# Mixture that waits per expert and combines on ScalarE and GpSimd, a gated FFN whose first matrix comes in column parts, and expert choice that transposes between z blocks

## The chip, the core and the metric

The program runs on one core of a Trainium2 chip. The metric is the device time of one execution in microseconds. A core has TensorE (PE, matrix products), VectorE (DVE), ScalarE (ACT), GpSimd (POOL) and SyncE (SP), which here only issues transfers. They run independently and wait for each other on semaphores. Before the change the median of three runs is 3298.66 us (3291.81 to 3300.5).

## What is computed

Two layers over 8 sequences of 512 tokens, 512 wide, in float32. Cut to what the change touches:

```python
# layer 0, second half: expert choice. 16 experts choose their tokens, all share one matrix
S = softmax(h @ router_w + router_b)
G, idx = top_k(S.T, k)                      # k = 256 of 4096 tokens per expert
y = scatter_add(G * (h[idx] @ expert_w + expert_b))
# layer 1, first half: its end is a gated feed-forward
h = rmsnorm(x, ffn_norm_w)
gate, value = split(h @ w_up.T)             # 512 -> 2 x 1024
down = (silu(gate) * value) @ w_down.T      # 1024 -> 512
# layer 1, second half: mixture of 8 experts, 2 per token
expert_out = gelu(x @ expert_w[e] + expert_b[e])
combined = g1 * expert_out[e1] + g2 * expert_out[e2]
out = x + gb * (combined @ out_w + out_b)
```

## The kernel before

Activations pass through DRAM in tiles of 128 tokens by 512. There are six parts, one after another, and each begins with a barrier and its own buffers: modulation, the state-space scan, `expert_choice`, `attention`, `gated_ffn` and `mixture`. In each, every engine has a program of its own, written out by hand. `over_pairs` runs a step for each batch (two written out at the start, a loop over pairs, two at the end), `over_tiles` for each of the 32 token tiles. An engine works in its written order: what stands behind a wait waits too. `at_least` is a wait on a semaphore, `hold` a small semaphore step between two waits.

A product in near-float32 accuracy is three products of rounded halves (`three_pass`, lines 773 to 775): each matrix is split into a high part, rounded by ScalarE, and a low part, the remainder, subtracted by VectorE or GpSimd. `WeightParts` does this for weights, part by part through staging buffers: `load` (line 751) on SP, `round_high` (755) on ScalarE, `subtract_low` (760) on GpSimd for every third part, `subtract_low_dve` (766) on VectorE for the others. `wait_all` makes an engine wait for all parts.

`expert_choice`. For each batch VectorE takes the statistics of x (983, 987) and normalises it (996), PE transposes it (1088, 16 transposes in four groups j), ScalarE modulates each group into a high part and a full copy (953, 955), GpSimd subtracts the low part (920). PE then computes the router rows (12 products) and four z blocks of 12 products each, one per 128 tokens, with four small transposes of the logits after the first block (1115). VectorE adds a bias to each z block (1012), and after the fourth computes the probabilities (1016 to 1025). GpSimd multiplies z by the gate (935). PE transposes batch b+1 just before the rows of b. VectorE normalises batch b+2 before the z biases of b.

`gated_ffn`. For each tile: ScalarE sums squares (1946), GpSimd takes the inverse root (1890, 1893), VectorE forms g (2001), PE transposes it (2157), ScalarE and VectorE split it (1951, 2007), PE forms gate and value for two halves of 512 columns (`up`, 24 products a half), ScalarE takes SiLU (1961), and so on to the second matrix (`down`). `w_up` is split in 8 parts (a quarter of the rows by half of the columns), `w_down` in 4. PE transposes the first g, waits for all 12 parts and starts.

`mixture`. Tokens were scattered into one region per expert. VectorE makes a plan (2495 to 2523): which of the 72 slot tiles belongs to which expert and row. SP writes 16 blocks of zeros behind the regions (2350, 2351), eight of them at rows that it must load from the plan (2349). The 16 parts of the expert weights and 2 of the output matrix go through four staging buffers, two of which are the x buffers. PE waits for all of them, then runs 72 tiles: four transposes (2621) and 12 products each. ScalarE rounds (2457), VectorE takes the remainder (2538) and adds the bias (2546), ScalarE takes GELU (2461), SP stores. Then combining, per token tile T: GpSimd gathers the two expert rows of each token with two indirect transfers (2440), into buffers that alternate, so the gather of T waits for the combination of T-2. VectorE multiplies the first rows by their gate (2570) and adds the weighed second (2573, "the combination"). PE transposes (2652), ScalarE rounds (2477), VectorE subtracts (2579), PE projects (12 products). VectorE adds the output bias (2585), multiplies by the modulation (2587) and adds x3 (2590) in buffer `y`, where SP has loaded x3 (2394) and from which it stores the output (2409). `y` has two places, and the load of x3 for T+1 waits for the store of T-1:

```python
def load_x3(T, t):
    at_least(sp, s["x3_in"], T * 16)
    hold(sp, s["pause_sp"])
    at_least(sp, s["stored"], (T - 1) * 16)
```

VectorE's order in step T of combining is: remainder of T+1, combination of T+2, slot copy of T+4, finish of T-1. PE's: transposes of T+1, projection of T. ScalarE's: rounding of T.

## Time and profile before

| | |
|---|---|
| median of 3 runs | 3298.66 us |
| profiled execution, its own time | 3293.93 us |
| its span | 3292.1 us |
| PE busy | 2698.4 us, 82% |
| VectorE busy | 2090.2 us, 63% |
| ScalarE busy | 1657.0 us, 50% |
| GpSimd busy | 1525.5 us, 46% |
| mean granted TensorE clock | 0.915 |

The span is the time from the first to the last instruction. A busy share is an average over parts with different limits, so it must be read by stretch. Expert choice runs from about 970 us of the span, the gated FFN from 2068.66, the mixture from 2813.53; its expert tiles begin at 2877 and combining at 3120. Times in rows of the timeline are counted from the span's start. PE means products, PEld weight loads (which overlap), SPq the transfers issued by SP. A matmul's busy time is longer than the step to the next, since they overlap.

### The profile page before, as it was taken

The numbers are of one execution on the slowest core, as the hardware profiler recorded it, in microseconds if no ns is written. First come the engines' busy times: TensorE is split into PE (matmuls) and PEld (weight loads), VectorE is DVE, ScalarE is ACT, GpSimd is POOL, SyncE is SP. The second block draws the span as 40 slices with busy tenths as digits, with TensorE's granted clock in tenths as the row PEclk, the third lists the DMA queues.
The fourth block names the chain that finished last, engine by engine and source line by source line (L and its number), as shares of the span: only waits on it lengthen the run. The fifth ranks groups of instructions, "written<-read, shape, count | busy, mean of one in ns | idle before, by whom it ended". The sixth has DMA issues, their size and how long they took to land. (4 is left out here: it accounts for less than half of the span.)

```text
span 3292.1 us, 59218 instructions
## 1 busy us (share of the span) xinstructions
PE 2698.4 (82%) x18656; PEld 2202.7 (67%) x18657; DVE 2090.2 (63%) x3414; ACT 1657.0 (50%) x4255; POOL 1525.5 (46%) x1422
## 2 busy tenths in 40 slices
PE   6388888888858925999999998499999998099776
PEld 1277777777755614777777776388888887088655
DVE  2388898898965465888878885244444444344377
ACT  0488777888743203888888888211111111233210
POOL 0289999999975523555555554111222212200043
PEclk9599999999988957999999999799999998599998
DMA  3212221122223212111111110311222221644476
GB/s 155 61 53 81 81 81 61 61 81 69 71 95 104 74 64 64 46 59 40 59 47 46 59 40 17 120 51 52 74 74 74 74 74 58 235 153 162 153 214 198
DMA packets 139777, 283.18 MB, mean 86 GB/s; under 512 B 19360, under 2 KB 20896, under 8 KB 138336
## 3 DMA queue, kind: packets, MB, share of 16 engines
q1 hardware_dynamic: 129264, 246.16, 22.3%
q0 software_dynamic: 10240, 33.56, 3.2%
q8 instruction: 149, 2.44, 0.3%
q14 instruction: 124, 1.02, 0.1%
HBM read 189.03 MB, written 90.64 MB: 85 GB/s over the span
## 5 line engine op out<-in xcount | busy, mean ns | idle before, releaser
L345 POOL TENSOR_TENSOR state_out<-state,c_row 128x512 f32<-128x512 f32 x512 | 656.3, 1314 | 68.2 <-DVE state L516 45.8
L516 DVE TENSOR_TENSOR_SCAN state<-decay,drive_ps 128x512 f32<-128x512 f32 x512 | 599.6, 1205 | 88.3 <-PE drive_ps L643 63.7
L1391 ACT ACTIVATE a_prob<-a_prob,a_top 128x128 f32<-128x128 f32 x1024 | 398.1, 396 | 34.8 <-DVE a_top L1496 34.8
L430 ACT ACTIVATE decay<-delta,a_neg 128x512 f32<-128x512 f32 x512 | 355.3, 715 | 79.6 <-DVE state L516 79.2
L1327 POOL TENSOR_TENSOR a_prob<-a_prob,a_inv 128x512 f32<-128x512 f32 x256 | 276.5, 1095 | 224.8 <-DVE a_inv L1508 224.8
L654 PE MATMUL y_ps<-ssm_ident,state_out 128*128 128x128 f32 x2048 | 317.4, 282 | 50.5 <-POOL state_out L345 40.3
L654 PEld LDWEIGHTS y_ps<-ssm_ident,state_out 128*128 128x128 f32 x2048 | 236.4, 144 | 109.9 <-POOL state_out L345 90.2
L424 ACT ACTIVATE u_times_b<-delta_xT,bT 128x512 f32<-128x512 f32 x320 | 228.0, 713 | 5.9 <-PE drive_ps L645 5.8
L2440 POOL DMA_INDIRECT m_x<-scratch_sorted_y,m_slots x64 | 72.1, 1126 | 326.8 <-DVE m_slots L2563 316.8
L1967 ACT CAST f_a_hi<-f_turned 128x512 fp32r<-128x512 f32 x64 | 34.4, 589 | 375.3 <-PE f_turned L2180 375.3
L645 PE MATMUL drive_ps<-ssm_ident,u_times_b 128*128 128x128 f32 x1280 | 201.6, 283 | 25.5 <-ACT u_times_b L424 13.3
L643 PE MATMUL drive_ps<-diag_b,delta_xT 128*128 128x128 f32 x1536 | 206.3, 278 | 6.3 <-issue 3.9
L1503 DVE TENSOR_TENSOR a_prob<-a_mask,a_score 128x512 f32<-128x512 f32 x256 | 168.3, 678 | 65.1 <-PE a_score L1640 58.5
L1391 ACT ACTIVATION_READ_ACCUMULATOR a_prob<-a_prob,a_top 128x1 f32 x1024 | 198.1, 193 | 0.0
L643 PEld LDWEIGHTS drive_ps<-diag_b,delta_xT 128*128 128x128 f32 x1536 | 188.9, 194 | 9.5 <-issue 4.8
L645 PEld LDWEIGHTS drive_ps<-ssm_ident,u_times_b 128*128 128x128 f32 x1280 | 154.7, 146 | 35.3 <-DVE state L516 15.5
L773 PE MATMUL a_work<-w_qkv_hi,a_g_lo 128*128 128x512 f32 x384 | 161.6, 421 | 12.7 <-PEq L1588 9.2
L1496 DVE TENSOR_REDUCE a_top<-a_prob 128x4 f32<-128x512 f32 x256 | 168.4, 679 | 0.0
L1601 PE MATMUL a_work<-a_ident,a_prob 128*128 128x128 f32 x1024 | 135.6, 276 | 35.8 <-DVEq L1492 27.1
L1890 POOL TENSOR_SCALAR f_small<-f_ssq 128x1 f32<-128x1 f32 x32 | 10.1, 314 | 321.5 <-ACT f_square L1946 321.5
L775 PE MATMUL a_work<-w_qkv_hi,a_g_hi 128*128 128x512 f32 x384 | 156.1, 406 | 0.0
L774 PE MATMUL a_work<-w_qkv_lo,a_g_hi 128*128 128x512 f32 x384 | 154.9, 403 | 0.0
(334 smaller groups left out, 6826.7 us busy)
## 6 DMA issues: line engine op xcount, KB each, us to landing
c_row<-scratch_c_rows SPq DMA_DIRECT2D x128, 256.0 KB, 3.1
m_x<-scratch_sorted_h SPq DMA_DIRECT2D x72, 256.0 KB, 2.6
scratch_sorted_y<-m_y SPq DMA_DIRECT2D x72, 256.0 KB, 2.1
wmod_sb<-in_L_wmod SPq DMA_DIRECT2D x2, 6144.0 KB, 25.0
x_in<-in_x_rows SPq DMA_DIRECT2D x8, 1024.0 KB, 5.7
x_res<-in_x_rows SPq DMA_DIRECT2D x8, 1024.0 KB, 6.3
scratch_x<-x_res SPq DMA_DIRECT2D x8, 1024.0 KB, 5.5
b_x<-scratch_x SPq DMA_DIRECT2D x8, 1024.0 KB, 6.9
```

Of the source, the lines that this page charges most:

```text
L345: nc.gpsimd.tensor_tensor(out_n[:, i % RING], state[:, i % RING], c_row[:, n % 4], ALU.mult).then_inc(s["out_done"], 1)
L424: nc.scalar.mul(u_times_b[:, k % 2, tt], uT[:, par, tt], bT[:, par, tt, n:n + 1]).then_inc(s["scaled_done"], 1)
L430: nc.scalar.activation(decay[:, i % RING], delta[:, par, j], ACT.Exp, scale=a_neg[:, j, n:n + 1]).then_inc(s["decay_done"], 1)
L516: nc.vector.tensor_tensor_scan(state[:, slot], decay[:, slot], drive_ps[bank_of(i)][:], 0.0, ALU.mult, ALU.add).then_inc(s["scan_done"], 1)
L643: last = nc.tensor.matmul(out, uT[:, par, t, cols], diag[:, DIAGONAL.index(n) % 3, t], start=True, stop=True)
L645: last = nc.tensor.transpose(out, u_times_b[:, SCALED.index(n) % 2, t, cols], ident[:])
L654: last = nc.tensor.matmul(y_ps[t][:, j * P:(j + 1) * P], out_n[:, i % RING, t * P:(t + 1) * P], ident[:], start=(i == 0), stop=(i >= UN - ...
L773: nc.tensor.matmul(out, lhs[1], rhs[0], start=start, stop=False)
L1327: nc.gpsimd.tensor_tensor(prob[:, n], prob[:, n], inv[:, n].rearrange("p (a k) -> p a k", k=1).broadcast_to([P, 4, P]), ALU.mult).then_inc ...
L1391: last = nc.scalar.activation(prob[:, n, k], prob[:, n, k], ACT.Exp, scale=-1.0, bias=top[:, n, k:k + 1], accum_out=sums[:, n, k:k + 1])
L1496: nc.vector.tensor_reduce(top[:, n], prob[:, n], AX.X, ALU.min).then_inc(s["top_done"], 1)
L1503: nc.vector.tensor_tensor(prob[:, n], mask[:].rearrange("p (a k) -> p a k", a=1).broadcast_to([P, 4, P]), score_ps[n % 4][:], ALU.subtract ...
```

## The change

*Expert choice.* PE transposes group t of batch b+1 before z block t of b, instead of all four groups before the rows. ScalarE computes the router's logit rows of b before it modulates b+1. VectorE normalises b+2 after the probabilities of b.

*Gated FFN.* `w_up`'s parts are now two of its four row groups by 512 columns, in the order in which PE uses them, and PE waits for each part before its first use (`wait_part`). r1 and x2 of tile 0, the norm weights and the identity are loaded first, the other constants after the first four parts, the modulation rows last. Rounding the first g moves between parts on ScalarE and VectorE.

*Mixture.* The staging buffers are two and no longer x's. Parts 0 to 3 are rounded by ScalarE, with their remainders on VectorE and GpSimd in turn; parts 4 to 17 are loaded, copied and subtracted by GpSimd alone, which counts `expert_ready`. PE waits per tile for its expert's number, which it reads from `tile_needs`. SP writes the fixed zero blocks first and loads the biases after all zero blocks. In combining, x3 has four buffers of its own (the staging ones) and is loaded two tiles ahead; GpSimd multiplies bias and modulation once per batch and adds this to x3; ScalarE weighs the first rows of T+2 before it rounds T; VectorE is left with the combination, the remainder, one multiplication and one addition.

```diff
@@ expert choice: ScalarE, VectorE, PE @@
         def step(b, par, last):
             if last == 0:
                 full_of(0, 0)
+            rows_of(b)
             if last is None or last < BATCH - 1:
                 full_of(b + 1, 1 - par)
-            rows_of(b)
             act.wait_ge(s["sub_done"], b + 1)
...
             if last is None or last < BATCH - 2:
                 front(b + 2, par)
-            if last is None or last < BATCH - 2:
-                norm(b + 2, par)
             at_least(dve, s["z_stored"], (b - 1) * 16)
...
                                     ALU.mult).then_inc(s["prob_done"], 1)
+            if last is None or last < BATCH - 2:
+                norm(b + 2, par)
...
         def step(b, par, last):
             if last == 0:
-                turn(0)
-            if last is None or last < BATCH - 1:
-                turn(b + 1)
+                for j in range(KT):
+                    turn(0, j)
...
             for t in range(TT):
                 tok = slice(t * P, (t + 1) * P)
+                if last is None or last < BATCH - 1:
+                    turn(b + 1, t)
                 at_least(pe, s["z_biased"], b * TT + t - 1)
@@ gated FFN @@
-    for k in range(KT):
-        for cols in (slice(0, INTER), slice(INTER, 2 * INTER)):
-            parts.append((d["w_up"].rearrange("(k p) n -> k p n", p=P)[k][:, cols], up_hi[:, k, cols], up_lo[:, k, cols]))
+    for half in range(2):
+        for base in (0, INTER):
+            cols = slice(base + half * DM, base + (half + 1) * DM)
+            parts += [(up_dram[:, ks, cols], up_hi[:, ks, cols], up_lo[:, ks, cols]) for ks in pairs]
...
+        load(0, 0)
+        sp.dma_start(nw[:], d["ffn_norm_w"].partition_broadcast(P)).then_inc(s["first_in"], 16)
+        sp.dma_start(ident[:], d["ident"]).then_inc(s["first_in"], 16)
+        for c in range(4):
+            weights.load(nc, sp, c)
...
-        load_rep(0, 0)
-        for F in range(3):
+        for F in (1, 2):
             load(F, F)
         for c in range(4, len(parts)):
             weights.load(nc, sp, c)
+        load_rep(0, 0)
...
+        sum_squares(0, 0)
+        for c in range(4):
+            weights.round_high(nc, act, c)
+            if c == 1:
+                g_high(0)
+        sum_squares(1, 1)
+        for c in range(4, len(parts)):
+            weights.round_high(nc, act, c)
         act.wait_ge(s["const_in"], 16 * NCONST)
         nc.scalar.copy(rw_hi[:], rw[:]).then_inc(s["rw_in"], 1)
...
                 for k in range(KT):
+                    if first and k % 2 == 0:
+                        weights.wait_part(pe, 4 * half + 2 * which + k // 2)
                     last = three_pass(nc, out[:], (g_hi[:, k], g_lo[:, k]), (up_hi[:, k, cols], up_lo[:, k, cols]),
...
         turn_g(0)
-        weights.wait_all(pe)
-        pe.wait_ge(s["rw_in"], 2)
@@ mixture @@
-    stage = [m.sb(f"moe_stage{i}", [P, 2 * DM]) for i in range(2)] + [x[:, 2 * i:2 * i + 2].rearrange("p a n -> p (a n)") for i in range(2)]
-    weights = WeightParts(m, "moe", parts, stage, every=3)
+    stage = [m.sb(f"moe_stage{i}", [P, 2, DM]) for i in range(2)]
+    SHARED = 4
+    x3 = [stage[i][:, k] for i in range(2) for k in range(2)]
...
+        load_part(0)
+        load_part(1)
+        sp.wait_ge(s["zero_set"], 1)
+        for e in range(EXPERTS):
+            sp.dma_start(d["sorted_h"][EXPERTS * REGION + e * P:EXPERTS * REGION + (e + 1) * P], zero).then_inc(s["zeroed"], 16)
+        sp.wait_ge(s["plan_done"], 1)
+        for e in range(EXPERTS):
+            row = sp.value_load(end_row[0:1, e:e + 1], min_val=e * REGION, max_val=e * REGION + TOKENS)
+            sp.dma_start(d["sorted_h"][bass.ds(row, P)], zero).then_inc(s["zeroed"], 16)
         sp.dma_start(bias[:], d["expert_b"].rearrange("e n -> (e n)").partition_broadcast(P)
                      .rearrange("p (e n) -> p e n", e=EXPERTS)).then_inc(s["bias_in"], 16)
+        load_part(2)
+        load_part(3)
...
         def load_x3(T, t):
             at_least(sp, s["x3_in"], T * 16)
             hold(sp, s["pause_sp"])
-            at_least(sp, s["stored"], (T - 1) * 16)
-            hold(sp, s["pause_sp"])
-            sp.dma_start(y[:, t % 2], x3_dram[T]).then_inc(s["x3_in"], 16)
+            at_least(sp, s["out_done"], T - 3)
+            hold(sp, s["pause_sp"])
+            sp.dma_start(x3[t], x3_dram[T]).then_inc(s["x3_in"], 16)
...
-                if edge is None or edge < TILES - 1:
-                    load_x3(T + 1, (t + 1) % TT)
+                if edge is None or edge < TILES - 2:
+                    load_x3(T + 2, (t + 2) % TT)
...
+        for c in range(SHARED, SHARED + 2):
+            load_next(c)
+        for c in range(SHARED, len(parts)):
+            pool.wait_ge(part_in[c], 16)
+            nc.gpsimd.tensor_copy(parts[c][1], stage[c % 2][:]).then_inc(s["pool_high"], 1)
+            pool.wait_ge(s["pool_high"], c - SHARED + 1)
+            low_part(c)
+            pool.wait_ge(s["pool_low"], lows_by_pool(c))
+            if c + 2 < len(parts):
+                load_next(c + 2)
+            if c % 2 and c < 2 * EXPERTS:
+                pool.sem_inc(s["expert_ready"], 1)
...
+        def add_ob(T, t, b):
+            pool.wait_ge(s["x3_in"], (T + 1) * 16)
+            pool.wait_ge(s["ob_gated"], b + 1)
+            nc.gpsimd.tensor_tensor(x3[t], x3[t], gated_ob[:], ALU.add).then_inc(s["x3_done"], 1)
...
+        def weigh_first(T, t, b):
+            act.wait_ge(s[f"rows0_in{t % 2}"], (2 * b + t // 2 + 1) * 16)
+            act.wait_ge(s["gates_done"], 3)
+            nc.scalar.mul(x[:, t % 2], x[:, t % 2], gates[:, 0, bass.ds(T, 1)]).then_inc(s["first"], 1)
+
+        for T in range(2):
+            weigh_first(T, T, 0)
+
+        def token_step(T, t, b, edge):
+            if edge is None or edge < TILES - 2:
+                weigh_first(T + 2, (t + 2) % TT, b + (t + 2) // TT)
+            c_high(T, t)
...
         def combine(T, t, b):
-            half = 2 * b + t // 2 + 1
-            for choice in range(2):
-                dve.wait_ge(s[f"rows{choice}_in{t % 2}"], half * 16)
-            at_least(dve, s["combined"], T)
-            nc.vector.tensor_scalar(x[:, t % 2], x[:, t % 2], gates[:, 0, bass.ds(T, 1)], None, ALU.mult).then_inc(s["first"], 1)
+            dve.wait_ge(s[f"rows1_in{t % 2}"], (2 * b + t // 2 + 1) * 16)
             dve.wait_ge(s["first"], T + 1)
...
-            nc.vector.tensor_tensor(total[:], e_ps[t][:], ob, ALU.add).then_inc(s["out_a"], 1)
+            nc.vector.tensor_tensor(total[:, t % 2], e_ps[t][:], rep[:, par], ALU.mult).then_inc(s["out_a"], 1)
             dve.wait_ge(s["out_a"], T + 1)
-            nc.vector.tensor_tensor(total[:], total[:], rep[:, par], ALU.mult).then_inc(s["out_b"], 1)
-            dve.wait_ge(s["out_b"], T + 1)
-            dve.wait_ge(s["x3_in"], (T + 1) * 16)
-            nc.vector.tensor_tensor(y[:, t % 2], y[:, t % 2], total[:], ALU.add).then_inc(s["out_done"], 1)
+            dve.wait_ge(s["x3_done"], T + 1)
+            at_least(dve, s["stored"], (T - 1) * 16)
+            nc.vector.tensor_tensor(y[:, t % 2], x3[t], total[:, t % 2], ALU.add).then_inc(s["out_done"], 1)
...
         def expert_product(j, t):
...
-            expert = pe.value_load(tile_expert[0:1, bass.ds(j, 1)], min_val=0, max_val=EXPERTS - 1)
+            needs = pe.value_load(tile_needs[0:1, bass.ds(j, 1)], min_val=1, max_val=EXPERTS)
+            pe.wait_ge(s["expert_ready"], needs)
+            hold(pe, s["pause_pe"])
+            expert = needs - 1
```

ScalarE in the combining stage, before (`m_turn0` and `m_turn1` are the two PSUM buffers of the transposed combination, `m_x_hi` its rounded part):

```order
L2461 ACTIVATE m_y<-m_y 128x512 x3
L2477 CAST m_x_hi<-m_turn0 128x512
L2477 CAST m_x_hi<-m_turn1 128x512
L2477 CAST m_x_hi<-m_turn0 128x512
L2477 CAST m_x_hi<-m_turn1 128x512
```

and now (`m_x` holds the gathered rows, `m_gates` the gates):

```order
L2543 ACTIVATE m_y<-m_y 128x512 x3
L2564 ACTIVATE m_x<-m_x,m_gates 128x512 x3
L2559 CAST m_x_hi<-m_turn0 128x512
L2564 ACTIVATE m_x<-m_x,m_gates 128x512
L2559 CAST m_x_hi<-m_turn1 128x512
L2564 ACTIVATE m_x<-m_x,m_gates 128x512
L2559 CAST m_x_hi<-m_turn0 128x512
```

Three weighings now stand ahead of the first rounding, and one between any two.

VectorE in expert choice, one batch of it, before (`b_xn` is the normalised x, `b_z` a z block with its bias, `b_prob` the probabilities):

```order
L983 BN_STATS b_stats<-b_x 128x6 x4
L987 BN_AGGR b_mv<-b_stats 128x2 x4
L991 COPY b_mod<-mod_cols 128x32
L996 TENSOR_SCALAR b_xn<-b_x,b_mv,b_rstd 128x512 x4
L1012 TENSOR_TENSOR b_z<-b_z_ps,b_eb 128x512 x4
L1016 TENSOR_REDUCE b_top<-b_logit_ps 128x4
L1018 TENSOR_TENSOR b_logit<-b_logit_ps,b_top 128x64
L1021 TENSOR_REDUCE b_total<-b_logit 128x4
L1023 RECIPROCAL b_inv<-b_total 128x4
L1025 TENSOR_TENSOR b_prob<-b_logit,b_inv 128x4x16
L983 BN_STATS b_stats<-b_x 128x6 x4
```

and now:

```order
L987 BN_STATS b_stats<-b_x 128x6 x4
L991 BN_AGGR b_mv<-b_stats 128x2 x4
L1014 TENSOR_TENSOR b_z<-b_z_ps,b_eb 128x512 x4
L1018 TENSOR_REDUCE b_top<-b_logit_ps 128x4
L1020 TENSOR_TENSOR b_logit<-b_logit_ps,b_top 128x64
L1023 TENSOR_REDUCE b_total<-b_logit 128x4
L1025 RECIPROCAL b_inv<-b_total 128x4
L1027 TENSOR_TENSOR b_prob<-b_logit,b_inv 128x4x16
L995 COPY b_mod<-mod_cols 128x32
L1000 TENSOR_SCALAR b_xn<-b_x,b_mv,b_rstd 128x512 x4
```

The copy of the modulation and the four normalisations moved from ahead of the z biases to behind the probabilities.

## Rows read from the trace of the kernel before

**Rows 1.** The page: its first line.

```profile
span 3292.1 us, 59218 instructions
```

**Rows 2.** Busy time by stretch: PE, PEld, DVE, ACT, POOL, PEclk, DMA share, GB/s.

```profile
2877.00:3111.00 234.00, 232.57 (x1144) 191.42 (x1144) 98.24 (x143) 83.10 (x142) 0.00 (x0) 0.99 0.47 156
...
3134.00:3282.00 148.00, 112.00 (x487) 86.00 (x488) 114.25 (x207) 17.61 (x30) 64.23 (x56) 0.93 0.72 214
```

**Rows 3.** Chain of waits of the last stage: start us, us, what.

```profile
3114.50 4.72 DMA m_bias<-in_out_b
...
3139.45 3.23 DMA out_dram<-m_y
...
3278.23 3.11 DMA out_dram<-m_y
```

**Rows 4.** Wait list of the combining stretch: us in total, times, longest.

```profile
DVE m_y L2590 <- DMA m_y<-scratch_x: 27.4, 20, 2.5
```

**Rows 5.** Timeline of combining: start us, us, what, idle before and releaser.

```profile
3120.29 1.00 POOL L2440 DMA_INDIRECT m_x<-scratch_sorted_y,m_slots  x1 [250.28 <-DVE m_slots L2563]
...
3133.17 0.75 DVE L2573 SCALAR_TENSOR_TENSOR m_comb<-m_x,m_gates 128x512 f32<-128x512 f32 x1
...
3134.68 0.59 ACT L2477 CAST m_x_hi<-m_turn 128x512 fp32r<-128x512 f32 x1 [4.04 <-PE m_turn L2652]
...
3134.84 0.94 POOL L2440 DMA_INDIRECT m_x<-scratch_sorted_y,m_slots  x1 [2.22 <-DVE m_slots L2563]
...
3135.30 0.69 DVE L2579 TENSOR_TENSOR m_x_lo<-m_turn,m_x_hi 128x512 fp32r<-128x512 f32 x1 [1.29 <-ACT m_x_hi L2477]
```

**Rows 6.** The gathers of line 2440, issue to landing.

```profile
DMA to landing us min/median/max: 3.3/3.9/5.5
```

**Rows 7.** The page: costliest groups on ACT and POOL.

```profile
L424 ACT ACTIVATE u_times_b<-delta_xT,bT 128x512 f32<-128x512 f32 x320 | 228.0, 713 | 5.9 <-PE drive_ps L645 5.8
...
L345 POOL TENSOR_TENSOR state_out<-state,c_row 128x512 f32<-128x512 f32 x512 | 656.3, 1314 | 68.2 <-DVE state L516 45.8
```

**Rows 8.** Timeline of the start of the gated FFN.

```profile
2068.66 0.34 SPq L1817 DMA_DIRECT2D f_ident<-in_ident  x1
...
2106.87 2.35 POOL L760 TENSOR_TENSOR down_lo<-ffn_stage,down_hi 128x1024 fp32r<-128x1024 f32 x1 [3.41 <-ACT down_hi L755]
...
2109.43 0.76 PE L773 MATMUL f_gate<-up_hi,f_g_lo 128*128 128x512 f32 x1 [22.05 <-POOL down_lo L760]
...
2114.68 0.58 PE L773 MATMUL f_value<-up_hi,f_g_lo 128*128 128x512 f32 x1
...
2125.10 0.47 PE L773 MATMUL f_gate<-up_hi,f_g_lo 128*128 128x512 f32 x1 [1.45 <-ACT f_g_hi L1951]
```

**Rows 9.** Timeline of the start of the mixture, and the transfer of its biases.

```profile
2820.11 0.17 DVE L2495 CAST m_end_row<-next_row 128x8 int32<-128x8 f32 x1 [23.52 <-DMA m_start<-in_region_start]
...
2839.28 0.39 SPq L751 DMA_DIRECT2D moe_stage<-in_expert_w  x1
...
2840.96 0.34 SPq L2350 DMA_DIRECT2D scratch_sorted_h<-m_y  x1
...
2877.41 0.79 PE L773 MATMUL m_e<-ex_hi,m_x_lo 128*128 x1 [1.09 <-ACT m_x_hi L2457]
...
m_bias<-in_expert_b SPq DMA_DIRECT2D x1, 2048.0 KB, 12.8
```

**Rows 10.** Timeline of VectorE in expert choice.

```profile
981.96 1.92 DVE L996 TENSOR_SCALAR b_xn<-b_x,b_mv,b_rstd 128x512 f32<-128x512 f32 x4 [1.52 <-POOL b_rstd L914]
...
1035.97 0.69 DVE L1012 TENSOR_TENSOR b_z<-b_z_ps,b_eb 128x512 f32<-128x512 f32 x1 [2.03 <-PE b_z_ps L775]
...
1037.84 0.24 DVE L1025 TENSOR_TENSOR b_prob<-b_logit,b_inv 128x64 f32<-128x64 f32 x1
...
1043.85 4.91 DVE L996 TENSOR_SCALAR b_xn<-b_x,b_mv,b_rstd 128x512 f32<-128x512 f32 x4
...
1056.65 0.69 DVE L1012 TENSOR_TENSOR b_z<-b_z_ps,b_eb 128x512 f32<-128x512 f32 x1 [2.03 <-PE b_z_ps L775]
```

More of the change, by code:

```diff
@@ L2158, in turn_g, with up @@
             last.then_inc(s["g_full"], 1)
-        def up(T, half):
+        def up(T, half, first=False):
             if half == 0:
@@ L2164, in up @@
             at_least(pe, s["acts_done"], (T - 1) * 2 + half + 1)
-            for out, base in ((gate_ps[half], 0), (value_ps[half], INTER)):
+            for which, (out, base) in enumerate(((gate_ps[half], 0), (value_ps[half], INTER))):
                 cols = slice(base + half * DM, base + (half + 1) * DM)
                 for k in range(KT):
+                    if first and k % 2 == 0:
+                        weights.wait_part(pe, 4 * half + 2 * which + k // 2)
                     last = three_pass(nc, out[:], (g_hi[:, k], g_lo[:, k]), (up_hi[:, k, cols], up_lo[:, k, cols]),
@@ L2443, in gather, with gate_ob, gathers @@
                 ).then_inc(s[f"rows{choice}_in{t % 2}"], 16)
-        over_tiles(pool, lambda T, t, b, edge: gather(T, t))
+        def gate_ob(b, par):
+            pool.wait_ge(s["rep_in"], (b + 1) * 16)
+            if isinstance(b, int) and b == 0:
+                pool.wait_ge(s["ob_in"], 16)
+            at_least(pool, s["x3_done"], b * TT)
+            nc.gpsimd.tensor_tensor(gated_ob[:], rep[:, par], ob, ALU.mult).then_inc(s["ob_gated"], 1)
+        def add_ob(T, t, b):
+            pool.wait_ge(s["x3_in"], (T + 1) * 16)
+            pool.wait_ge(s["ob_gated"], b + 1)
+            nc.gpsimd.tensor_tensor(x3[t], x3[t], gated_ob[:], ALU.add).then_inc(s["x3_done"], 1)
+        def gathers(b, par, last):
+            for t in range(TT):
+                T = b * TT + t
+                edge = None if last is None else last * TT + t
+                if edge == 0:
+                    gather(0, 0)
+                    gather(1, 1)
+                if edge is None or edge < TILES - 2:
+                    gather(T + 2, (t + 2) % TT)
+                if t == 0:
+                    gate_ob(b, par)
+                add_ob(T, t, b)
+        over_pairs(pool, BATCH, gathers)
     @block.scalar
     def _(act):
-        act.wait_ge(s["gates_step"], 1)
+        for c in range(SHARED):
+            act.wait_ge(part_in[c], 16)
+            nc.scalar.copy(parts[c][1], stage[c % 2][:]).then_inc(s["act_high"], 1)
         nc.scalar.activation(ratio[:, 0], d["behind"][:], ACT.Exp).then_inc(s["exp_done"], 1)
-        for c in range(len(parts)):
-            weights.round_high(nc, act, c)
         def x_high(j, t):
@@ L2531, in _ @@
         nc.vector.tensor_tensor(gates[:, 1], gates[:, 0], ratio[:, 0], ALU.mult).then_inc(s["gates_done"], 1)
-        for c in range(len(parts)):
-            weights.subtract_low_dve(nc, dve, c)
         def x_low(j, t):
```

139 lines of the change are left out of this document (77 added, 62 removed).

## The prediction

> **What bounds the kernel now.** I read the page first: the span is 3292.1 us [rows 1], and the slices show PE full in the long middle of most stages, with thin digits where a stage begins and in the last stage. The diff touches those thin places, so the next view is the busy time by stretch [rows 2]. While the experts run, PE is busy 232.57 of 234 us: 72 tiles of 12 products and 4 transposes, 3.2 us each, nothing to gain but the way in. In the combining stretch PE is busy 112 of 148 us. The chain of waits tells why [rows 3]: from the store at 3139.45 to the one at 3278.23 it runs through one store of the output per tile, 29 tiles in 138.8 us, 4.8 us a tile, since the load of x3 into the same two buffers waits for the store before it. The wait list agrees: DVE's last addition waits 27.4 us, 20 times, for that load [rows 4]. The timeline of one tile [rows 5] gives what a new order would be made of. Last come the starts of the FFN and the mixture [rows 8, 9], where PE waits for all weights, and expert choice [rows 10], with 20.7 us between the last z blocks of two batches (1035.97 to 1056.65).
>
> **1. Combining: a new loop.** Removed: x3 shares no buffer with the output, the bias product, and DVE's weighing of the first row set. That takes away the 4.8 us limit of stores. Added: ScalarE weighs tile T+2 *before* it rounds tile T, as the order rows show. Follow it. VectorE's order is unchanged: low part of T+1, then combination of T+2. The low part of T+1 waits for ScalarE's rounding of T+1; this stands behind ScalarE's weighing of T+3; this waits for the gather of T+3; and that may start only after the combination of T+1, whose buffer it takes. So combination T+1 to combination T+2 is now a closed loop with one whole gather in it. Before, ScalarE did not wait for gathers, and one gather was spread over two tiles.
> Its price: combination start 3133.17 to gather start 3134.84, 1.67 us [rows 5]; the gather to landing 3.3 least, 3.9 median [rows 6], I take 3.8; the weighing on ScalarE, 713 ns for 128x512 in row L424 [rows 7], starts the rounding some 0.7 later; rounding start 3134.68 to low part start 3135.30, 0.62 [rows 5]; low part to combination 0.72 (0.69 busy and a handover). Sum 1.67+3.8+0.7+0.62+0.72 = 7.5 us a tile. Ends: 7.0 with the least landing, 8.2 if landing is 4.5.
> What lies beside it: PE's 3.2 us a tile, or 6.2 if all at the lower clock; POOL's two gathers and the new addition (some 1.0 to 1.3 each, L345 [rows 7]), under 4; the load of x3, two tiles ahead, which frees POOL about 1 us before the next gather may go. None of these exceeds 7.5.
> Stage: the first gather starts at 3120.29 [rows 5] and the span ends at 3292.1: 171.8 us. After: 7.4 us to the second combination (two gathers), 29 loops of 7.5 = 217.5, then about 16 for the last tiles (transpose, two products at up to 5.2 each, two additions, a store of 3.2). 241 us, so **+69 us** (+54 to +90).
> The way in gains: the gathers no longer wait for the output bias, which goes out at 3114.50 and holds them until 3120.29; what stays is the same 0.8 us of start. **-5 us**.
>
> **2. Mixture start.** PE's first product is at 2877.41 because all 18 weight parts and x's staging come first [rows 9]. After: PE needs the zero rows, x, the first four parts and ScalarE's exponential behind them. SP writes the 8 fixed zero blocks at once and, from the rounded row ends (2820.11), the 8 others: 1.7 us each (2839.28 to 2840.96 is one register load), to about 2834. Behind them in the queue stand the biases and parts 2, 3, 3 MB; the 2 MB of biases took 12.8 us to land beside as much of weights [rows 9], so 3 MB and what is left of the zero rows end near 2847. Then ScalarE rounds parts 2 and 3, changes its table, computes the exponential and the first x: PE's first product near 2853. **-24 us** (-17 to -28). Later experts are prepared by POOL, some 5 us a part (2.35 for the low part as at 2106.87 [rows 8], a copy of 1.2 to 2.4, a DMA issue), 10 us an expert, against 3.2 x about 9 tiles = 29 us of PE work on each: hidden. If that cover went, each late expert would cost its 10 us.
> PE also gets one wait on a register and one semaphore step per tile. Its queue shows no gap at present, the register load included, so I bound it by 0 and 0.3 us a tile and take 0.05: **+4 us** (0 to 22).
>
> **3. FFN start.** The stage's first transfer goes out at 2068.66, PE's first product at 2109.43 after the last low part (2106.87), and the second tile's at 2125.10 [rows 8]. After: r1 is loaded first, so the first transpose is near 2075, and g's low part at 2079. The first tile's parts then arrive one by one. SP holds parts 4 to 7 behind the landing of the second r1 and x2 loads, so they are issued near 2082 and are ready between 2089 and 2094; PE ends tile 0 near 2097. ScalarE still rounds all twelve parts before its first gating, the last near 2099, so tile 1 starts near 2103 and not at 2125. The 12 products from 2109.43 took 5.25 us, half speed, and a start after a wait pays this again: 2.6. 22 less 2.6: **-19 us** (-13 to -23). The wait moves from PE's first tile to its second.
>
> **4. Expert choice.** Removed from PE's path: about 3.3 us of transposes and waits between z blocks. Moved: VectorE normalises x for batch b+2 *after* the probabilities of b. Let T be the end of the last z block. PE does the router rows to T+3.1 and then wants that normalised x. VectorE ends the probabilities at T+2.3 (1035.97 to 1037.84+0.24 [rows 10]); then come a small copy and four normalisations: 1.92 us alone at 981.96, but 4.91 at 1043.85 beside POOL. POOL's four z products (1.3 each, as L345) now stand behind its low parts, from T+0.3 to T+5.5, so the first two normalisations cost 1.2 and the others 0.5: ready at T+6.7. PE waits 3.6 us. Period: 16.0 of work (four times 3.2, 2.8 for rows, 0.4 for logits) + 3.6 + 0.4, and up to 2.5 for a stretch at the lower clock = 20.0 to 22.5; I take 21.6 against 20.7. Six such periods, less 1 for the first batch: **+5 us** (-5 to +11).
> The trace first: normalising next to POOL takes 4.91 us against 1.92. The Trainium skill (SBUF — State Buffer, section "SBUF: two separate sides") calls the port pair that VectorE and GpSimd share an exclusive lock held for the whole instruction. The trace agrees: 1.2 us each is the pace of POOL's own instructions. By this rule the move lands the normalisation on POOL's z products and the sum is the +5 above; priced at the lone 1.92 us, x would be ready at T+4.5 and the stage would come out near -8.
>
> **Sum.** 69 - 5 - 24 + 4 - 19 + 5 = +30 us. On the profiled execution's own 3293.93 (span 3292.1): 3324. The median of the runs shown is 3298.66, 4.7 above it, so the changed kernel's median should be about **3328 us**.
>
> **Rivals.** (a) The loop is not closed: ScalarE's wait for the gather is always met early, and combining runs at POOL's pace of 4.0 us a tile. Then the stage falls by 26 instead of rising by 69: 3328 - 95 = 3233, faster. For it: DVE and the stores get much lighter, and the x3 loads go two ahead. Against: the order itself puts a whole landing, 3.3 us at least, into each tile. It decides if combination to combination falls under 4.8 us. 0.08. (b) The loop is there but short, 6.5 us: -29, 3299, no change. For it: a quieter DMA system, as stores and loads are spread out. Against: the least landing seen alone gives 7.0. 0.07. (c) Forecast, 0.70. (d) The register wait on PE is not covered and costs 0.3 us a tile: 72 x 0.3 = 22 for 4, 3346. For it: PE must fetch the value before it may test the semaphore; against: today's load of the same kind shows no gap. 0.08. (e) Expert choice gains as it says, since normalisation misses POOL: -13, 3315. 0.07.
>
> **Range and chances.** 3300 to 3352 holds (c), (d), (e) and the ends of their terms. A change below 0.3% (10 us) can't be told from none. Faster 0.09: (a) and a little. Same 0.07: (b). Slower 0.84.
>
> **What would show it.** Combining: starts of the combinations 7.5 us apart, ScalarE's weighing waiting for the DMA of the gathered rows, and a mean PE share near 45%; at 4 us apart, step 1 is wrong and so is the sign. Mixture: first product some 39 us after the stage's first transfer instead of 64. FFN: first product near 11 us after the first transfer, then a wait before tile 1. Expert choice: a PE wait of 3 to 4 us for the normalised x between the rows and the first z block. If the two starts gain what I say and the total is not slower, then step 1 failed.

## The result and the profile after

The changed kernel takes 3370.86 us (median of 4 runs, 3368.97 to 3372.47) against 3299.58 for the kernel before, measured beside it (4 runs). The ratio is 1.0223, 95% interval 1.0211 to 1.0235: slower by 2.2%. The forecast was 3328 us with a range of 3300 to 3352. The sign was right; the size was wrong, and the time lies outside the range.

The page of the kernel after, first line; it answers to [rows 1]:

```profile
span 3369.1 us, 59410 instructions
```

The profiled spans differ by 3369.1 - 3292.1 = 77.0 us. Reading where each stage's first transfer, first product and first gather start in both traces cuts these 77 us into five pieces:

| Stretch | before, us | after, us | difference | forecast |
|---|---|---|---|---|
| start of span to the FFN's first transfer (holds expert choice) | 2068.66 | 2075.32 | +6.7 | +5 |
| that to the mixture's first transfer (holds the FFN's start) | 744.87 | 731.38 | -13.5 | -19 |
| that to the experts' first product | 63.88 | 35.35 | -28.5 | -24 |
| that to the first gather (72 tiles, the way in) | 242.88 | 248.18 | +5.3 | -1 |
| that to the end (combining) | 171.8 | 278.9 | +107.1 | +69 |

**Combining.** Three views of the kernel after. First the timeline of one tile (start us, us, what, idle before and its releaser), to be laid beside [rows 5]:

```profile
3135.36 0.74 DVE L2665 SCALAR_TENSOR_TENSOR m_comb<-m_x,m_gates 128x512 f32<-128x512 f32 x1
...
3137.02 1.35 POOL L2497 DMA_INDIRECT m_x<-scratch_sorted_y,m_slots  x1 [1.86 <-DVE m_slots L2659]
3137.67 0.34 SPq L2440 DMA_DIRECT2D out_dram<-m_y  x1
3138.20 0.33 SPq L2425 DMA_DIRECT2D moe_stage<-scratch_x  x1
3138.68 0.96 POOL L2497 DMA_INDIRECT m_x<-scratch_sorted_y,m_slots  x1 [0.30 <-issue]
3142.16 0.72 ACT L2564 ACTIVATE m_x<-m_x,m_gates 128x512 f32<-128x512 f32 x1 [7.43 <-DMA m_x<-scratch_sorted_y,m_slots]
...
3142.79 0.56 ACT L2559 CAST m_x_hi<-m_turn 128x512 fp32r<-128x512 f32 x1
3143.39 0.69 DVE L2671 TENSOR_TENSOR m_x_lo<-m_turn,m_x_hi 128x512 fp32r<-128x512 f32 x1 [5.88 <-ACT m_x_hi L2559]
3143.99 0.74 DVE L2665 SCALAR_TENSOR_TENSOR m_comb<-m_x,m_gates 128x512 f32<-128x512 f32 x1
```

This is the loop of the prediction, link for link: combination, gather, landing, weighing on ScalarE, rounding, low part, next combination. Four of its five links have the forecast size: 1.66 us (1.67), weighing to rounding 0.63 (0.7), rounding to low part 0.60 (0.62), low part to combination 0.60 (0.72). The fifth does not: gather 3137.02 to weighing 3142.16 is 5.14 us where 3.8 was taken. Note what stands inside it: a store and a load of 256 KB go out on SP 0.65 and 1.18 us after the gather, the second gather 1.66 after it. In the kernel before they follow later: behind the gather at 3180.55 the load goes out at 3182.97 and the store at 3184.68.

Second, the chain of waits (start us, us, what) has the gather in every turn:

```profile
3137.02 5.11 DMA m_x<-scratch_sorted_y,m_slots
...
3145.65 5.30 DMA m_x<-scratch_sorted_y,m_slots
```

Third, the wait list of 3100 to 3360 us (us in total, times, longest):

```profile
ACT m_x L2564 <- DMA m_x<-scratch_sorted_y,m_slots: 215.8, 30, 8.7
DVE m_x_lo L2671 <- ACT m_x_hi L2559: 175.8, 32, 7.2
...
PE m_turn L2744 <- DVE m_comb L2665: 94.6, 29, 5.3
```

The view of line 2497, the gathers, to compare with [rows 6]:

```profile
DMA to landing us min/median/max: 3.4/4.7/6.4
```

ScalarE stands 7.2 us per tile before its weighing, waiting for gathered rows; VectorE waits for ScalarE, PE for VectorE. The wait of [rows 4] on the load of x3 is gone as intended, and this one stands in its place. The 32 combinations run from 3097.5 to 3354.0; from the third (3110.26) to the 31st (3350.86) they are 8.59 us apart. Over these 28 steady turns the time from the first gather to the weighing is 5.04 us in the mean, and the other four links make 3.55 (forecast 3.71). The turn before them, from the second combination (3098.75) to the third, takes 11.51 us: GpSimd puts the bias product (3101.61) and an addition (3103.03) ahead of the gather of tile 3, counted from 0 (3104.44).

The busy time of the stretch (us, PE, PEld, DVE, ACT, POOL, PEclk, DMA share, GB/s) has a sign of the prediction that did not come:

```profile
3100.00:3360.00 260.00, 161.23 (x495) 121.36 (x494) 82.17 (x150) 36.99 (x62) 118.30 (x100) 0.72 0.41 127
```

PE is 62% busy and not 45%, since its granted clock is 0.72 here where it was 0.93 [rows 2]: the same products take longer. In the tile shown the transposes that the rounding needs (3136.16) end 5.5 us before it, so this does not lengthen the loop.

**The starts.** The timeline of the kernel after at its FFN start, answering to [rows 8]:

```profile
2075.32 0.34 SPq L1834 DMA_DIRECT2D f_r<-scratch_r  x1
...
2087.87 0.76 PE L777 MATMUL f_gate<-up_hi,f_g_lo 128*128 128x512 f32 x1 [4.39 <-DVE f_g_lo L2017]
...
2090.45 1.97 SPq L755 DMA_DIRECT2D ffn_stage<-in_w_up  x4
...
2099.52 0.47 PE L777 MATMUL f_gate<-up_hi,f_g_lo 128*128 128x512 f32 x1 [3.15 <-ACT up_hi L759]
...
2114.77 0.76 PE L777 MATMUL f_gate<-up_hi,f_g_lo 128*128 128x512 f32 x1 [5.22 <-DVE f_g_lo L2017]
```

The first product is at 12.6 us (forecast 11) and a wait stands before tile 1, as said. But the second four parts leave SP at 15.1 us after the stage's start and not at 13, PE stands 3.15 us in the middle of tile 0 as well, and tile 1 starts at 39.5 us instead of 34.

The mixture's start, answering to [rows 9]: the timeline.

```profile
2806.70 0.34 SPq L2363 DMA_DIRECT2D m_ident<-in_ident  x1
...
2842.05 0.79 PE L777 MATMUL m_e<-ex_hi,m_x_lo 128*128 x1 [3.29 <-DVE m_x_lo L2634]
```

The transfer of the biases in the list of transfers (count, KB, median us to landing):

```profile
m_bias<-in_expert_b SPq DMA_DIRECT2D x1, 2048.0 KB, 8.2
```

The first product comes 35.35 us after the stage's first transfer (forecast 39). The biases took 8.2 us to land and not the 12.8 of [rows 9]. Fewer loads of weights travel beside them; that this is the reason was not tested.

**The experts' first tiles** are a piece that the prediction did not have. Busy time by stretch of the kernel after (us, PE, PEld, DVE, ACT, POOL, PEclk, DMA share, GB/s):

```profile
2860.00:2880.00 20.00, 17.17 (x83) 13.48 (x82) 6.11 (x10) 5.65 (x10) 18.11 (x13) 1.00 0.77 238
2880.00:2900.00 20.00, 15.28 (x74) 11.89 (x73) 6.86 (x10) 5.30 (x10) 17.90 (x15) 1.00 0.79 246
2900.00:2950.00 50.00, 49.87 (x248) 40.93 (x248) 21.45 (x31) 17.72 (x31) 6.60 (x4) 1.00 0.55 178
```

The chain of waits in the same place:

```profile
2858.35 4.72 DMA scratch_sorted_y<-m_y
...
2886.38 4.82 DMA scratch_sorted_y<-m_y
```

And the wait list of 2858 to 2900 us:

```profile
DVE m_y L2642 <- DMA scratch_sorted_y<-m_y: 14.1, 7, 2.5
```

For 40 us PE is 81% busy, (17.17 + 15.28)/40, while in the kernel before it is busy 232.57 of 234 us [rows 2]. In these 40 us POOL prepares weights without a pause, the DMA system moves 238 to 246 GB/s, and each store of y takes 4.1 to 4.8 us, longer than the 3.2 us of a tile. From 2900 on PE is busy 49.87 of 50 us: the new wait on a register costs nothing that can be seen.

### The profile page after: what moved, and what is told of

The parts are those of the page before. It is cut to its first block and busy times, and to the rows that moved or that the text cites. A ratio compares the mean times of both kernels' runs of the same rounds, so it can differ in the third digit from the quotient of the medians.

```text
span 3369.1 us, 59410 instructions
## 1 busy us (share of the span) xinstructions
PE 2756.1 (82%) x18656; PEld 2244.0 (67%) x18657; DVE 2040.0 (61%) x3341; ACT 1665.1 (49%) x4273; POOL 1626.3 (48%) x1500
## 5 line engine op out<-in xcount | busy, mean ns | idle before, releaser
L645 PEld LDWEIGHTS drive_ps<-ssm_ident,u_times_b 128*128 128x128 f32 x1280 | 155.3, 147 | 34.7 <-DVE state L516 15.0
## 6 DMA issues: line engine op xcount, KB each, us to landing
c_row<-scratch_c_rows SPq DMA_DIRECT2D x128, 256.0 KB, 3.2
m_x<-scratch_sorted_h SPq DMA_DIRECT2D x72, 256.0 KB, 2.7
scratch_sorted_y<-m_y SPq DMA_DIRECT2D x72, 256.0 KB, 2.2
```

The lines of the kernel that those rows point to most:

```text
L645: last = nc.tensor.transpose(out, u_times_b[:, SCALED.index(n) % 2, t, cols], ident[:])
```

## The experiments

Each time was measured beside the kernel before on the same chip. Its median is 3296.62 us for experiments 1 to 4, 3295.97 for 5 to 8 and 3296.78 for 9 and 10, against 3299.58 beside the changed kernel, so a difference between two groups carries some 3 us. Experiments 2, 3 and 8 leave data out and rest on one run each.

### 1. Open the loop: the order of two statements

```diff
+            c_high(T, t)
             if edge is None or edge < TILES - 2:
                 weigh_first(T + 2, (t + 2) % TT, b + (t + 2) // TT)
-            c_high(T, t)
```

> The changed kernel with one edit: ScalarE rounds tile T before it weighs tile T+2. Loop theory (a whole gather stands between one combination and the next because ScalarE's rounding waits behind the weighing): the gather is then spread over two tiles again, combinations 3.8 to 4.7 us apart instead of 8.8, bound by GpSimd's 3.9 of work a tile plus its 0.8 to start; the stage from first gather to end falls from 279 us to 140 to 170, the whole to 3235 to 3265. Rival, slow gathers (they land late whatever the order, and POOL or the queue is what paces): stays above 7 us a tile and above 3330 us.

Measured 3281.39 us (3277.68 to 3283.58), ratio 0.9953 (0.9937 to 0.9970): 89 us less than the changed kernel (86.5 when each is set against the kernel before on its own chip), and 0.5% faster than before. In the traces the stretch from the first gather to the end falls from 278.9 to 184.8 us. Only the order of two statements on ScalarE differs, so the closed loop is shown. The follow-up pace was missed (3235 to 3265 expected): the tile's view of the combinations, with their first and last start, gives (3264.8 - 3101.7)/31 = 5.3 us a tile. The view of the combinations:

```profile
L2665 DVE SCALAR_TENSOR_TENSOR m_comb<-m_x,m_gates x32: 735/744/2295, 3101.7 to 3264.8; 128x512 f32<-128x512 f32 x32
```

The wait list of 3110 to 3260 us:

```profile
ACT m_x L2564 <- DMA m_x<-scratch_sorted_y,m_slots: 113.1, 28, 5.9
...
POOL moe_stage L2512 <- DMA moe_stage<-scratch_x: 27.2, 13, 3.5
```

The load of x3 two tiles ahead stands on SP behind the store of the tile before. POOL's bias addition waits for it, and POOL's next gather stands behind the addition. This reading is what experiment 7 tests.

### 2 and 3. Why a landing takes 5.1 us: take away the neighbours

In the changed kernel, first the load of x3 brings 16 of its 512 columns, then the store of the output is cut to 16 columns as well. The rest of x3 is left out, in the second also the rest of the output.

```diff
-            sp.dma_start(x3[t], x3_dram[T]).then_inc(s["x3_in"], 16)
+            sp.dma_start(x3[t][:, 0:16], x3_dram[T][:, 0:16]).then_inc(s["x3_in"], 16)
...
-            sp.dma_start(out_dram[T], y[:, t % 2]).then_inc(s["stored"], 16)
+            sp.dma_start(out_dram[T][:, 0:16], y[:, t % 2, 0:16]).then_inc(s["stored"], 16)
```

> The changed kernel, where each load of x3 brings only 16 of 512 columns (the rest of the added rows is left out). Burst theory: the first gather of a tile lands after 5.1 us and not the 3.4 to 3.8 of a quiet moment because the output store and the x3 load start within 1.2 us of it and share the transfer engines: landing falls by 0.6 to 0.9 us, 29 loops give 17 to 26 us, whole near 3348. Rival, GpSimd's own issue is slow (VectorE's additions hold it up): landing stays 5.1, whole within 5 us of 3371.

Measured 3349.13 us (one run), 21.7 under the changed kernel.

> The same, and the output store also writes only 16 of 512 columns (most of the output is left out). Burst theory: the first gather has the engines to itself and lands after 3.4 to 3.9 us, loops of 7.4 to 7.6 as the prediction had them, whole 3325 to 3335. Rival, issue on GpSimd is slow: landing 5 us, whole above 3360.

Measured 3333.8 us (one run), another 15.3 less. The gathers' line of the list of transfers (3110 to 3230 us; the last number is the median from issue to landing), of the changed kernel:

```profile
m_x<-scratch_sorted_y,m_slots POOLq DMA_INDIRECT x28, 4.8
```

with the small load of x3:

```profile
m_x<-scratch_sorted_y,m_slots POOLq DMA_INDIRECT x31, 4.2
```

with the small load and the small store:

```profile
m_x<-scratch_sorted_y,m_slots POOLq DMA_INDIRECT x34, 3.7
```

and one turn of the last one's loop, from its timeline:

```profile
3123.17 0.74 DVE L2665 SCALAR_TENSOR_TENSOR m_comb<-m_x,m_gates 128x512 f32<-128x512 f32 x1
...
3124.83 1.33 POOL L2497 DMA_INDIRECT m_x<-scratch_sorted_y,m_slots  x1 [1.98 <-DVE m_slots L2659]
...
3128.54 0.72 ACT L2564 ACTIVATE m_x<-m_x,m_gates 128x512 f32<-128x512 f32 x1 [6.01 <-DMA m_x<-scratch_sorted_y,m_slots]
...
3130.38 0.74 DVE L2665 SCALAR_TENSOR_TENSOR m_comb<-m_x,m_gates 128x512 f32<-128x512 f32 x1
```

With both neighbours gone, gather to weighing is 3.71 us, and combination to combination 3130.38 - 3123.17 = 7.2, near the 7.5 that the prediction had. Over the 28 steady turns of each trace a turn takes 8.59, 7.86 and 7.38 us, and from gather to weighing it is 5.04, 4.32 and 3.83 us in the mean: what the turn loses, 0.73 and 0.48, the landing loses, 0.72 and 0.49. From the first gather to the end the three traces take 278.9, 256.0 and 241.5 us. So the load of x3 is worth 22.9 us of the stage and the store 14.5, together 37.4, where the whole miss of the combining step was 38.1. The Trainium skill (DMA: Bandwidth & Descriptors, section "Issuing engines are not separate DMA queues") states that transfers run on the same 16 DMA engines and interleave there, whichever engine started them; the trace agrees: POOL's gather lands 1.1 us later (4.8 against 3.7, the median over both gathers of a tile) because of two transfers that another engine started.

### 4. Expert choice alone, put into the kernel before

The whole of that stage's code is taken from the changed kernel, nothing else.

> The kernel before with expert choice alone changed. Theory: PE waits for the normalised x that VectorE now makes after the probabilities, periods of 21.7 and 22.7 us for 20.6: 5 to 8 us slower than before, 3304 to 3308. Rival (the traces' 6.6 us come from the runs, not the edit): within 2 us of before.

Measured 3300.04 us (3298.01 to 3307.91), ratio 1.0012 (1.0003 to 1.0022), +3.4 us (+1 to +7), where 5 to 8 were expected. The stage costs a little and gains nothing. PE's wait list in expert choice says why; before (1000 to 1153 us):

```profile
PE b_turn L1088 <- ACT b_full L955: 16.5, 12, 2.3
```

and with the stage exchanged (1000 to 1160 us):

```profile
PE b_turn L1088 <- DVE b_xn L996: 22.0, 6, 3.7
```

Twelve short waits for ScalarE are gone, six of 3.7 us for VectorE's normalised x have come: the 3.6 us of the prediction.

### 5. The FFN alone, put into the kernel before

As in experiment 4, with the FFN's code and its wait for one column part.

> The kernel before with the gated FFN of the changed kernel alone. In the two traces the stretch from the FFN's first transfer to the mixture's first one is 13.5 us shorter after the change. Theory (the gain belongs to the FFN's own code, and the later stages neither give nor take): about 13 to 14 us faster than before, ratio near 0.996. Rival (the shorter stretch partly comes from what the FFN finds done when it starts, or the mixture takes it back): under 8 us faster.

Measured 3282.41 us (3282.26 to 3284.08) against 3295.97, ratio 0.9956 (0.9939 to 0.9972): -13.6 us. It equals the -13.5 of the two traces (the interval of the ratio is -9 to -20 us), so this gain is the FFN's own and no other stage takes it back.

### 6. Normalise earlier

```diff
             for t in range(TT):
                 ...
                 nc.vector.tensor_tensor(z[:, par, t], z_ps[t % 2][:], eb[:], ALU.add).then_inc(s["z_biased"], 1)
+                if t == 1 and (last is None or last < BATCH - 2):
+                    norm(b + 2, par)
...
-            if last is None or last < BATCH - 2:
-                norm(b + 2, par)
```

> The changed kernel with VectorE's normalisation for batch b+2 moved from behind the probabilities of batch b to behind the second z bias of b. Theory (each period waits on the path z bias, probabilities, copy, normalisation, transpose): the normalised x is ready when PE wants it, 3 to 5 us less per batch in six batches, the distance of the last z biases falls from 21.7-22.9 to about 17-18.5 us, and the time is 18 to 30 us under the changed kernel, 3341 to 3353. Rival (POOL's z products, 5.0 us for four beside VectorE, or its low parts set the period): periods stay over 21 us and the time within 5 us of 3371.

Measured 3342.75 us (3340.92 to 3344.45), 28.1 under the changed kernel. Timeline of VectorE, the last z biases of two batches:

```profile
1057.90 0.69 DVE L1014 TENSOR_TENSOR b_z<-b_z_ps,b_eb 128x512 f32<-128x512 f32 x1 [0.76 <-PE b_z_ps L779]
...
1075.68 0.69 DVE L1014 TENSOR_TENSOR b_z<-b_z_ps,b_eb 128x512 f32<-128x512 f32 x1 [0.69 <-PE b_z_ps L779]
```

17.8 us from batch to batch instead of some 22, as expected. PE's wait for the normalised x fell from 22.1 to 5.2 us in all. The gain is larger than the 16.9 us of that wait. The rest shows in the busy time of 1010 to 1110 us, in the changed kernel:

```profile
1010.00:1110.00 100.00, 80.60 (x348) 57.56 (x348) 52.53 (x103) 29.61 (x46) 51.65 (x45) 0.88 0.33 104
```

and with the early normalisation:

```profile
1010.00:1110.00 100.00, 93.72 (x451) 66.02 (x450) 68.03 (x123) 36.57 (x57) 65.91 (x57) 1.00 0.36 116
```

With the long waits gone, the granted clock is 1.00 and not 0.88 (a mixture of the levels 1.2 and 2.4 GHz). That the clock is the rest was not tested by itself. The next stage, attention, starts its first transfer at 1244.40 us in the kernel before, at 1251.50 in the changed one and at 1223.69 here. So the change's idea for expert choice was good for some 21 us, and one line's place lost it.

### 7. Open loop, and x3 three tiles ahead

Experiment 1, and:

```diff
+        load_x3(2, 2)
...
-                if edge is None or edge < TILES - 2:
-                    load_x3(T + 2, (t + 2) % TT)
+                if edge is None or edge < TILES - 3:
+                    load_x3(T + 3, (t + 3) % TT)
```

> ScalarE rounds tile T before it weighs tile T+2, as in the first experiment, and x3 is loaded three tiles ahead instead of two. Theory (with the loop open the pace is set by POOL, whose addition of the bias waits 27.2 us in all for loads of x3 that go out only after the store of the tile before): the waits go, a combination every 4.2 to 4.8 us instead of 5.4, 18 to 30 us under the 3281.4 of the first experiment, 3251 to 3263. Rival (the DMA system or the products at the lower clock set 5.4): within 6 us of 3281.

Measured 3265.52 us (3262.98 to 3269.20), ratio 0.9905 (0.9887 to 0.9924), 15.9 under experiment 1 and just above the range expected. Of these, 10.9 us lie in the stretch from the first gather to the end (184.8 to 173.9); another 4.9 lie among the experts' tiles, which the edit does not touch. POOL's wait for x3 is gone (27.2 us then, 1.6 now), yet the pace is (3248.9 - 3095.4)/31 = 5.0 us and not 4.2 to 4.8, so part of the theory failed. The tile's views show what else is there. The kernel before:

```profile
L2590 DVE TENSOR_TENSOR m_y<-m_y,m_total x32: 691/693/695, 3138.6 to 3288.0; 128x512 f32<-128x512 f32 x32
```

and this one:

```profile
L2682 DVE TENSOR_TENSOR m_y<-moe_stage,m_total x32: 691/1242/2011, 3109.2 to 3258.2; 128x512 f32<-128x512 f32 x32
L2666 DVE SCALAR_TENSOR_TENSOR m_comb<-m_x,m_gates x32: 733/747/2259, 3095.4 to 3248.9; 128x512 f32<-128x512 f32 x32
```

The addition of 0.69 us takes 1.24 in the median and up to 2.0. In the timeline every one that takes 1.2 us or more overlaps an instruction of POOL's for the bias, and those of 0.69 us, but for one, overlap none:

```profile
3154.46 1.90 DVE L2682 TENSOR_TENSOR m_y<-moe_stage,m_total 128x512 f32<-128x512 f32 x1
...
3154.51 1.28 POOL L2513 TENSOR_TENSOR moe_stage<-moe_stage,m_gated_ob 128x512 f32<-128x512 f32 x1
```

The pace of the kernel before was (3275.0 - 3126.1)/31 = 4.8 us: with the loop open the stage still takes 173.9 us (3088.4 to 3262.3) against 171.8. What was moved to ScalarE and GpSimd bought nothing here; all of this version's gain is in the two starts. Which of POOL's chain, the landings (median 4.7) and VectorE's stretched additions sets the 5.0 was not separated. The landings also show that an open loop alone does not bring the 3.9 of [rows 6] back.

### 8. Small weight loads

```diff
-            nc.gpsimd.dma_start(stage[c % 2][:], parts[c][0]).then_inc(part_in[c], 16)
+            nc.gpsimd.dma_start(stage[c % 2][:, :, 0:16], parts[c][0][:, :, 0:16]).then_inc(part_in[c], 16)
```

> The changed kernel with POOL's loads of the expert weights from part 4 on bringing 16 of 512 columns of each row (the rest of each part is left out of the computation). Theory (of the experts' first tiles: the 256 KB loads of weights slow the stores of y, on which VectorE's bias addition waits 23.4 us between 2858 and 2900): the stretch from the first expert product to the first gather falls from 248.2 us to 240-243, and VectorE's wait for the stores from 23.4 to under 10 us. Rival 1 (the wait on a register and the semaphore step on PE take the time): stretch unchanged at 247-249. Rival 2 (POOL's preparing itself, by its port or by the readiness of expert 2, holds the tiles): unchanged as well, but with PE's gaps named after POOL.

Measured 3365.32 us (one run), 5.5 under the changed kernel. The stretch from first product (2846.11) to first gather (3084.90) is 238.8 us, 9.4 less than in the changed kernel and a little below the range expected. The six other traces with two full loads in flight (experiments 1, 2, 3, 6, 7 and 9) have 246.2 to 252.4 us here, so the gain is clear of their spread. The list of transfers of 2858 to 2900 us (count, KB, median us to landing), changed kernel:

```profile
moe_stage<-in_expert_w POOLq DMA_DIRECT2D x8, 512.0 KB, 5.1
scratch_sorted_y<-m_y SPq DMA_DIRECT2D x10, 256.0 KB, 4.3
```

and with small loads:

```profile
scratch_sorted_y<-m_y SPq DMA_DIRECT2D x14, 256.0 KB, 2.3
...
moe_stage<-in_expert_w POOLq DMA_DIRECT2D x8, 16.0 KB, 2.8
```

The stores of y land in 2.3 us instead of 4.3. POOL's work and PE's waits on the register are the same in both, and PE is busy 20.00 of 20 us from 2860 to 2880. So it is the bytes of the loads that held the first tiles. VectorE's wait for the stores from 2858 to 2900 us fell from 14.1 to 1.5. (The expectation gave the 23.4 us of 2840 to 3090 for this window and 256 KB for the 512 KB of a load; of the 23.4, 14.4 are left, all but 1.5 of them outside this window.)

### 9 and 10. The best version, and one load in flight

Experiments 6 and 7 together:

> The changed kernel with three orders changed together: ScalarE rounds before it weighs, x3 is loaded three tiles ahead, and VectorE normalises x of batch b+2 behind the second z bias of b. Theory (the stages are separate, so the gains add): 3265.5 less the 28.1 that the early normalisation gave by itself, 3237, ratio to before 0.982. Rival (the expert choice's gain is partly handed back by a later stage): 3245 or more.

Measured 3240.78 us (3233.35 to 3244.74), ratio 0.9837 (0.9821 to 0.9853): 1.6% faster than before, 4% than the change as made. That is 24.7 us less than experiment 7, for 28.1 alone and 3237 us expected, so the gains add up nearly whole.

The same, with POOL's load of part c+1 issued when part c has landed, instead of two in flight:

> The same kernel with at most one load of expert weights in flight on POOL (each goes out when the one before has landed) instead of two. Theory (it is the weight traffic beside the stores of y that holds the first tiles): a load lands in about 5 us and POOL's work on a part is 4.2 us, so the rate of loads falls only by a sixth or so, and 1 to 5 us come back of the 9.4 that loads of a few columns gave: 3232 to 3236. Rival (only much smaller loads help, or preparing the weights becomes late for an expert): within 1 us or slower than the other kernel of this pair.

Measured 3237.38 us (3232.12 to 3241.64), ratio 0.9821 (0.9805 to 0.9837). The two lie 3.4 us apart and their runs overlap. First product to first gather is 245.5 us (2814.77 to 3060.29) against 246.2 (2812.86 to 3059.01), a difference well under the spread given in experiment 8. Whether it helps stays open.

## Why the prediction was wrong in its size

The spans differ by 77.0 where +30 was summed. The 47 us between are these, by the prediction's steps.

**Step 1, the landing term: most of 38 us.** The loop, its members and its order were as forecast. The term that failed is "the gather to landing 3.3 least, 3.9 median [rows 6], I take 3.8": in the steady turns it measured 5.04 us. Over 28 turns that is 34.7 us more, and the other four links, 3.55 for 3.71, give 4.5 back. The number was a median of the kernel before, where the store and the load go out later behind a gather. In the changed kernel one combination releases all three, and store and load leave within 1.2 us of the gather. Experiments 2 and 3 take the two away one after the other and give 22.9 and 14.5 us back. The upper end of the term (8.2 us a tile at a landing of 4.5) was also too low: the slowest landing of [rows 6], 5.5, would have given an upper end of 9.2. The sentence that "stores and loads are spread out" in rival (b) had it the wrong way round.

The rest of the 38 us lies at the ends: 4.0 in the first turn, where GpSimd's bias product and addition, which the step set beside the loop, stand in it; 1.1 up to the second combination (8.5 for 7.4); 2.2 from the 31st to the end (18.2 for 16). Experiment 3 meets the forecast of 241 with 241.5 us partly by luck: its first turn is 3.4 us too long, and its 28 others, 7.38 for 7.5, take as much back.

**Step 2, the experts: 6 us, less 4.5 for their start.** The mixture's start gained 28.5 for a forecast 24: parts 2 and 3, which follow the biases, were there 28.0 us after the stage's first transfer, where ScalarE begins to round them (2834.69), and not at 33.5. The way in gained 4.9 for 5: from the transfer of the output bias to the first gather it was 5.8 us (3114.50 to 3120.29, [rows 3, 5]) and is 0.9 (3089.33 to 3090.23). But the tiles themselves took 10.2 us more (2842.05 to 3089.33, against 2877.41 to 3114.50) where 4 was set aside for the register wait. (In other traces of the same expert code the whole stretch is up to 2 us shorter or 4 longer.) The step asked whether POOL prepares weights in time (it does) and not what its loads do to the stores beside them. Rival (d) named a loss among the tiles from another cause; PE's full stretches and experiment 8 exclude that cause.

**Step 3, the FFN: 5.5 us.** -13.5, experiment 5 -13.6, for -19, just inside its own range. The second group of parts was issued 2 us later than forecast and ScalarE rounds the first of it at 21.8 us, so tile 0 had a gap of 3.15 us. The last of the twelve parts is rounded at 34.6 us for a forecast 30, and tile 1 came 5 us late behind it.

**Step 4, expert choice: 1.7 us.** +6.7 in the traces, +3.4 (+1 to +7) alone, for +5. PE's wait for the normalised x, 3.7 us a batch for 3.6, came as derived. In the changed kernel VectorE's copy and normalisation stand where the step put them, behind POOL:

```profile
1012.10 0.69 DVE L1014 TENSOR_TENSOR b_z<-b_z_ps,b_eb 128x512 f32<-128x512 f32 x1 [2.52 <-PE b_z_ps L779]
1012.10 5.00 POOL L939 TENSOR_TENSOR b_z<-b_z,b_gate 128x512 f32<-128x512 f32 x4
...
1014.65 1.27 DVE L995 COPY b_mod<-mod_cols 128x32 f32<-128x32 f32 x1
1015.83 2.92 DVE L1000 TENSOR_SCALAR b_xn<-b_x,b_mv,b_rstd 128x512 f32<-128x512 f32 x4
```

The last normalised row is ready at 1018.75, 6.65 us behind the z bias, for T+6.7 in the prediction.

Together: 38.1 for combining, 6.3 for the tiles and the way in, 5.5 for the FFN, 1.7 for expert choice, less 4.5 for the mixture's start, 47 us.

**The rivals.** (a), an open loop, was not this kernel; when experiment 1 made it so, the pace was 5.3 us and not 4.0, and 5.0 with x3 earlier; what sets that pace stays open. Its price was also off by its own terms: 7.4 + 29 x 4.0 + 16 is 139 us, a fall of 32 and not 26. (b) is excluded by 8.59 us a turn, (d) by PE's full stretches, (e) by experiment 4.

## What to carry to other kernels

When a change puts a wait into an in-order engine, follow the ring that it may close: here a weighing written one statement too early made every tile pay for a whole gather, and swapping the two statements gave 89 us back. Price a transfer inside such a ring by how it lands beside those that the same event releases, and not by its median in a kernel where they leave later; in this case the slow end of the old landings (5.5 us) was the nearer guess to 5.0. And when weights are loaded later, beside compute instead of ahead of it, look at who else is storing: the stores of a tile must still land within its time.

## What the hardware showed that was not expected

- A gather of 128 rows of 2 KB landed in 3.7 us (median) with its neighbours cut to 16 columns, 4.2 beside a 256 KB store, and 4.8 beside that store and a 256 KB load, both issued by SP within 1.2 us of it.
- A 256 KB store of y landed in 2.3 us, and in 4.3 us beside back-to-back 512 KB loads issued by POOL, while the DMA engines' busy share was 0.77 to 0.79 and not full. So a mean share below 0.8 did not mean that no transfer was slowed.
- A 0.69 us addition on VectorE took up to 2.0 us beside POOL's additions of 1.3 us (experiment 7).
